# Three expert down-projections per group in split f32r passes

## The edit

For experts 3, 4 and 5 of groups 1 to 7 the float32 down-projection becomes three f32r passes into the same bank. ScalarE rounds `h_gated` to `gated_hi` after the gelu of the next expert, VectorE subtracts to get `gated_lo`, and the parts of the three weights are made once, in groups 0 and 1.

```diff
+            def gated_high(g, i):
+                k = E * g + MIDDLE[i]
+                act.wait_ge(h_gated_ready, k + 1)
+                if g >= 2:
+                    act.wait_ge(down_mm, k - E + 1)
+                nc.scalar.activation(gated_hi[i][:], h_gated[k % NH][:], ACT.Copy).then_inc(gated_hi_ready, 1)
...
                     gelu(g, e)
                     if e == 1 and g >= 1:
                         linear(g - 1)
+                    if e - 1 in MIDDLE and g >= 1:
+                        gated_high(g, MIDDLE.index(e - 1))
+                    if e == 5 and g == 0:
+                        act.wait_ge(down_loaded, 32)
+                        nc.scalar.activation(down_hi[:], w_down[:, SU + MIDDLE[0]:SU + MIDDLE[0] + NM], ACT.Copy)\
+                            .then_inc(down_split, 1)
...
+            def gated_low(g, i):
+                k = E * g + MIDDLE[i]
+                dve.wait_ge(gated_hi_ready, NM * (g - 1) + i + 1)
+                if g >= 2:
+                    dve.wait_ge(down_mm, k - E + 1)
+                tt(gated_lo[i][:], h_gated[k % NH][:], gated_hi[i][:].bitcast(F32), ALU.subtract).then_inc(gated_lo_ready, 1)
...
                 if nxt:
                     chosen_gates(g + 1)
                 expert(g, 5)
+                gated_low(g, 0)
                 if nxt:
                     gates_out(g + 1)
                 expert(g, 6)
+                gated_low(g, 1)
+                gated_low(g, 2)
                 expert(g, 7)
...
             def expert_down(g, e):
                 k = E * g + e
+                if g >= 1 and e in MIDDLE:
+                    i = MIDDLE.index(e)
+                    pe.wait_ge(down_split, 2)
+                    pe.wait_ge(gated_hi_ready, NM * (g - 1) + i + 1)
+                    nc.tensor.matmul(ACC[:], down_hi[:, i, :], gated_hi[i][:], start=False, stop=False)
+                    nc.tensor.matmul(ACC[:], down_lo[:, i, :], gated_hi[i][:], start=False, stop=False)
+                    pe.wait_ge(gated_lo_ready, NM * (g - 1) + i + 1)
+                    nc.tensor.matmul(ACC[:], down_hi[:, i, :], gated_lo[i][:], start=False, stop=False)\
+                        .then_inc(down_mm, 1)
+                    return
                 pe.wait_ge(h_gated_ready, k + 1)
                 nc.tensor.matmul(ACC[:], w_down[:, SU + e, :], h_gated[k % NH][:], start=False, stop=(e == E - 1))\
                     .then_inc(down_mm, 1)
```

More of the change, by code:

```diff
@@ L19 @@
 KEPT = 128
+MIDDLE = (3, 4, 5)
+NM = len(MIDDLE)
 WF, WI, WH = 0, 1, 2
@@ L55, in build @@
         w_down = sb("w_down", [128, SU + E, 128])
+        down_hi = sb("down_hi", [128, NM, 128], F32R)
+        down_lo = sb("down_lo", [128, NM, 128], F32R)
         w_lin = sb("w_lin", [128, 2 * S])
@@ L116, in build @@
         h_gated = [sb(f"h_gated{p}", [128, N]) for p in range(NH)]
+        gated_hi = [sb(f"gated_hi{p}", [128, N], F32R) for p in range(NM)]
+        gated_lo = [sb(f"gated_lo{p}", [128, N], F32R) for p in range(NM)]
         x2 = sb("x2", [128, N])
@@ L172, in build @@
         expert_mm, gelu_ready, h_gated_ready, down_mm = sem("expert_mm"), sem("gelu_ready"), sem("h_gated_ready"), sem("down_mm")
+        down_split, gated_hi_ready, gated_lo_ready = sem("down_split"), sem("gated_hi_ready"), sem("gated_lo_ready")
         x2_ready = sem("x2_ready")
@@ L742, in routed_low, with down_low @@
                     .then_inc(routed_split, 1)
+            def down_low():
+                dve.wait_ge(down_split, 1)
+                tt(down_lo[:], w_down[:, SU + MIDDLE[0]:SU + MIDDLE[0] + NM], down_hi[:].bitcast(F32), ALU.subtract)\
+                    .then_inc(down_split, 1)
             def mask_gain():
@@ L803, in second_start @@
                 shared(1, 3)
+                down_low()
                 mask_gain()
```

## What the kernel has to compute

```python
h = jax.nn.silu(x_flat @ s_w1[e].T) * (x_flat @ s_w3[e].T)          # 2 shared experts
shared_out = shared_out + h @ s_w2[e].T
...
gates_full = jnp.sum(jax.nn.one_hot(topk_idx, N_EXPERTS, dtype=x.dtype) * gates[..., None], axis=1)
for e in range(N_EXPERTS):                                            # 8 routed experts, all computed
    h = jax.nn.gelu(x_flat @ r_w1[e].T, approximate=False)
    routed_out = routed_out + h @ r_w2[e].T * gates_full[:, e:e + 1]
out = (shared_out + routed_out) / (N_SHARED + TOP_K)
```

## Baseline

| | |
|---|---|
| median of 3 runs | 234.95 us (234.75 to 236.95) |
| the profiled execution, its own time | 234.57 us |
| its span in the profile | 232.8 us |
| TensorE matmuls (PE) busy | 223.8 us, 96% |
| VectorE (DVE) busy | 178.6 us, 77% |
| ScalarE (ACT) busy | 147.5 us, 63% |
| GpSimd (POOL) busy | 45.6 us, 20% |
| share of PE in the chain that ended last | 63% |
| granted TensorE clock | 1.0 of full speed |

### Profiler output for the unedited kernel

One profiled execution on the slowest core, in us unless ns is written; L12 is line 12 of the kernel. 1 busy time (PEld: TensorE's weight loads), 2 busy tenths in 40 slices (PEclk: granted clock), 3 DMA queues, 4 the chain that ended last, 5 costly groups with the idle time before them and its releaser, 6 DMA issues.

```text
span 232.8 us, 2838 instructions
## 1 busy us (share of the span) xinstructions
PE 223.8 (96%) x850; PEld 135.6 (58%) x850; DVE 178.6 (77%) x427; ACT 147.5 (63%) x252; POOL 45.6 (20%) x41
## 2 busy tenths in 40 slices
PE   8899999978989999999999999999999999999994
PEld 8585464553554746557465746557475756475752
DVE  3897989999798957979488957979487967842544
ACT  2877886821967478555878478565878468425741
POOL 0001323622402431032402322023401330000000
PEclk9999999999999999999999999999999999999999
DMA  6970091000460048002720048002630048003811
GB/s 187 341 276 1 11 339 51 0 0 0 140 236 0 13 132 301 2 0 84 262 100 3 1 138 307 0 3 76 226 146 0 0 141 302 5 0 109 309 47 49
DMA packets 10129, 25.25 MB, mean 108 GB/s; under 512 B 1408, under 2 KB 3456, under 8 KB 9984
## 3 DMA queue, kind: packets, MB, share of 16 engines
q1 hardware_dynamic: 9680, 24.78, 30.9%
q10 hardware_dynamic: 432, 0.27, 0.4%
HBM read 22.42 MB, written 2.62 MB: 108 GB/s over the span
## 4 chain that ended last, share of the span: by engine, by line
PE 63%; DVE 21%; DMA 6%; issue 5%; ACT 4%; SPq 1%; DVEq 0%; POOL 0%; ACTq 0%; POOLq 0%
PE bank L1019 16%; PE bank L986 8%; PE bank L885 7%; PE bank L886 7%; PE bank L887 7%; DVE h_gated L653 5%; DMA gates<-gate_dram 3%; PE bank L891 3%; PE bank L913 3%; PE two_banks L913 2%; DMA gate_dram<-gate_T 2%; DVE h_shared L643 2%; PE two_banks L1028 2%; PE two_banks L927 2%; DVE forget_norm L476 2%
## 5 line engine op out<-in xcount | busy, mean ns | idle before, releaser
L1019 PE MATMUL bank<-h_gated,w_down 128*128 128x512 f32 x128 | 62.8, 599 | 1.3 <-DVE h_gated L653 1.0
L885 PE MATMUL bank<-x_hi,w_hi 128*128 128x512 f32 x105 | 58.0, 552 | 0.6 <-DVE h_shared L643 0.6
L346 ACT ACTIVATE bank<-bank 128x512 f32<-128x512 f32 x56 | 32.7, 590 | 25.9 <-PE bank L887 25.3
L653 DVE TENSOR_TENSOR h_gated<-bank,gates 128x512 f32<-128x512 f32 x56 | 37.4, 683 | 12.2 <-ACT bank L346 6.1
L265 ACT ACT_TABLE_LOAD x34 | 43.6, 1283 | 1.3 <-PEq L1147 0.7
L886 PE MATMUL bank<-x_hi,w_lo 128*128 128x512 f32 x105 | 41.7, 397 | 0.0
L887 PE MATMUL bank<-x_lo,w_hi 128*128 128x512 f32 x105 | 41.4, 395 | 0.0
L1019 PEld LDWEIGHTS bank<-h_gated,w_down 128*128 128x128 f32 x128 | 23.4, 189 | 19.0 <-issue 8.9
L335 ACT ACTIVATE silu<-bank 128x512 f32<-128x512 f32 x24 | 14.2, 597 | 28.6 <-PE bank L887 25.7
L986 PE MATMUL bank<-h_shared,w_down 128*128 128x512 f32 x64 | 30.8, 603 | 0.6 <-DVE h_shared L643 0.6
L885 PEld LDWEIGHTS bank<-x_hi,w_hi 128*128 128x128 f32 x105 | 19.8, 188 | 15.4 <-issue 11.2
(11 more groups left out here) (131 smaller groups left out, 297.7 us busy)
## 6 DMA issues: line engine op xcount, KB each, us to landing
gates<-gate_dram SPq DMA_DIRECT2D x32, 512.0 KB, 5.7
out_T<-out_sb SPq DMA_DIRECT2D x7, 256.0 KB, 2.0
x_all<-in_xT SPq DMA_DIRECT2D x1, 1280.0 KB, 8.9
u_in<-in_uD SPq DMA_DIRECT2D x8, 128.0 KB, 3.1
x_all<-in_xT SPq DMA_DIRECT2D x3, 256.0 KB, 4.2
w_raw<-in_r1T SPq DMA_DIRECT2D x1, 512.0 KB, 5.8
w_down<-in_r2T SPq DMA_DIRECT2D x1, 512.0 KB, 6.9
gate_dram<-gate_T SPq DMA_DIRECT2D x8, 64.0 KB
```

What stands on the lines that cost most here:

```text
L346: nc.scalar.activation(UP[e][:], UP[e][:], ACT.Gelu).then_inc(gelu_ready, 1)
L653: tt(h_gated[k % NH][:], UP[e][:], gates[g % 2][:, e * N:(e + 1) * N], ALU.mult).then_inc(h_gated_ready, 1)
L885: nc.tensor.matmul(out, w_hi[:, w, :], hi, start=True, stop=False)
L1019: nc.tensor.matmul(ACC[:], w_down[:, SU + e, :], h_gated[k % NH][:], start=False, stop=(e == E - 1))\
```

## Expected

TensorE was taken to bound the kernel where the change acts, with late low parts from VectorE delaying it: 6 x 1.33 us for groups 1 to 6, less 0.5 us in the last, made +7.5 us, so 242.5 us, range 239 to 245.5.

## Timing with the edit

New time over old: 1.0613, so slower.

| | before | after |
|---|---|---|
| median | 235.0 us (6 runs, 234.73 to 236.95) | 249.55 us (6 runs, 248.01 to 250.46) |
| ratio to before, 95% interval | | 1.0613 (1.0579 to 1.0647) |
| the profiled execution: its own time, span | 234.57 us, 232.8 us | 250.13 us, 248.3 us |
| matmuls (PE) busy | 223.8 us, 96% | 229.2 us, 92% |
| share of PE and of VectorE (DVE) in the chain that ended last | 63%, 21% | 49%, 31% |

What follows compares the result with a forecast made beforehand.

Steps and rivals of the forecast that it cites:

- Three f32r passes take 0.70 us where a float32 product takes 0.86: TensorE's down-projections: three passes of 0.23 us replace one float32 product; 21 of them would save 3.4 us.
- the 0.5 forecast: Last group: no gate work on VectorE there, so it should keep its saving of 0.5 us.
- A subtraction costs VectorE what a product does, and stands in a row that has no idle time: VectorE, behind expert 5's product: about 0.61 us an operation without a wait; first subtraction done at 124.9, last about 126.95 us.
- The rival of a much faster subtraction: VectorE subtracts far quicker than a product reading PSUM; saving stands, 231.6 us; faster by over 1% given chance 0.07.
- TensorE is 1.25 to 1.4 us later in each of groups 1 to 6: TensorE waits for expert 5's late low part, so the next stage starts later; counted as 6 x 1.33 us.
- the 7.5 forecast: Whole kernel: 6 x 1.33 us lateness less 0.5 us in the last group, +7.5 us.
- the next stage held by expert 5's last pass and its low part: Middle group: expert 5's last pass starts only at about 127.0 us, the next stage at 127.2 to 127.35.
- The sum: Whole kernel: 6 x 1.33 - 0.5 = +7.5 us, giving 242.5 us.
- the forecast range: Whole kernel's time: 239 to 245.5 us around the predicted 242.5 us.
- ScalarE's later gelu adds nothing, since TensorE is late too: ScalarE's last gelu and the work after it come about as late as TensorE itself, so nothing is added.
- the 1.6 forecast: ScalarE: three casts of about 0.58 us, each waiting for a product, push its last gelu back some 1.6 us.

## Looking back

### Why the prediction was wrong

The main cause of the 14.55 us is that VectorE delivers the low parts too late, and TensorE stands still ahead of its third pass. With the three subtractions a group left out, casts and passes kept, the kernel took 240.16 us instead of 249.55. The waiting itself, less what the passes save, costs 9.6 us (244.62 us with the waits filled by small matmuls, against 235.06 us before on the same chip); the halved clock that follows the longest waits costs the other 4.9 us (249.55 - 244.62).

- *Three f32r passes take 0.70 us where a float32 product takes 0.86.* Right: in the last group, where nothing waits, the nine passes start 0.23 us apart, and the time from that group's first up-projection to the end fell from 17.87 to 17.33 us, 0.54 us for the 0.5 forecast.
- *A subtraction costs VectorE what a product does, and stands in a row that has no idle time.* Right: 0.678 us on average against 0.683 us, and the starts follow at 0.6 us. The Trainium skill says in "VectorE: DVE Perf Modes", section "The perf-mode tier table (the rule you actually need)", that a float32 operation on two tensors stays at the base rate, also when both lie in SBUF; these two durations agree. The rival of a much faster subtraction did not come true.
- *TensorE is 1.25 to 1.4 us later in each of groups 1 to 6.* This is the step that failed first. In size it held in groups 2, 4 and 5 (1.36, 1.35 and 1.34 us, by the distance from one group's first up-projection to the next one's). Group 3, from which the rows were read, came to 1.69. Groups 1 and 6, with the clock kept up, lost 2.34 and 2.16 us. One group's lateness was taken for that of all six. In group 6 VectorE's first product waited 1.20 us for the gates and came 3.15 us after TensorE's first up-projection, in group 1 it waited 0.39 us for them and came 4.14 us after; in groups 2, 4 and 5 it came 1.97 to 1.98 us after. The kernel before had a like lateness in group 6 (3.22 us), but there TensorE came to the low-rank product, which follows the three down-projections, only 0.55 us later than in group 3. All the waits together, less what the passes save, make 9.6 us for the 7.5 forecast. Where the size came out, there was some luck in it: the forecast had the next stage held by expert 5's last pass and its low part. In group 3 it was the third pass of expert 4 that waited (0.42 us, to 133.40), and expert 5's last pass followed at 134.20 without a wait, as its low part had been ready since 133.95. The two chains happen to end within 0.25 us of each other.
- *The sum had no term for TensorE's clock.* This is what carried the time out of the range. Third passes that started some 2.35 us after the second (1.95 and 1.98 us without a matmul) in groups 1 and 6 were followed by some 7 us at a granted clock of one half, 1.2 GHz, with passes 0.43 us apart; the waits of 0.9 and 1.2 us in groups 2 to 5 were not. With eight small matmuls in each long wait the third pass came just as late, the clock stayed up, groups 1 and 6 were 2.93 and 2.57 us shorter, and the 244.62 us lie inside the forecast range. The f32r passes are not to blame: with float32 products that waited for the same low parts the mean clock was 0.973 to 0.986 in all four executions, and the kernel before, with only a longer wait in groups 1 and 6, had 0.985 to 0.993 in all five (244.30 us). The two speeds are those that the Trainium skill gives in "TensorE: Matmul & The Clock Gate", section "What's actually happening": 1.2 GHz for an idle array and 2.4 GHz for a busy one. The trace has both speeds, with 0.43 and 0.23 us between passes, but here the lower one lasted through some 7 us in which TensorE was busy.
- *ScalarE's later gelu adds nothing, since TensorE is late too.* Right in the kernel as it is: the gelu came 1.58 us later, for the 1.6 forecast, and TensorE's wait for the second residual stayed at a single one of 0.8 us. But TensorE's own lateness hid a second cost: without the subtractions five more waits of 0.8 us came up at the linear product, which needs that residual, and with casts and subtractions made but not used the kernel took 239.94 us, 4.9 us more than before. In the kernel after the two costs did not add up: the wait for the low parts comes first in the group, and behind it the residual was there in time.

What stays open: what decides behind which long wait, and in which execution, the clock falls. In the kernel before, waits of 1.82 and 2.30 us brought it in one execution of four, and one of 3.36 us did not bring it in the execution that was profiled; with float32 products that waited for the low parts, 1.45 us brought it and 1.80 us in the same execution did not. Group 3 lost some 0.34 us more than groups 2, 4 and 5, and VectorE's first product came just that much later there (2.32 us after TensorE's first up-projection, for 1.98); what held that product is not shown. Nor did any run move the first subtraction ahead in VectorE's order: in group 3 the cast that it needs ended at 129.06 us and the subtraction began at 131.28, behind the product of expert 5. How much of the waiting is due to that place, and how much to VectorE's load, is not shown.

### What to carry to other kernels

Faster passes that need an operand from a busy engine are worth only what that engine has to spare between the operand's making and its use; count the operations that stand ahead of it in that engine's own order. Read the lateness in every stage that does the work, the first and the last group above all, and not in one from the middle. And where a change makes TensorE wait amid dense matmuls, ask what the clock does behind the wait and put it into the sum: here it was a third of the loss.

### What was not expected of the hardware

- The granted clock fell to half behind waits of 1.45 to 2.62 us without a matmul, amid stretches in which TensorE was busy throughout, and stayed there for some 3 to 7 us with TensorE busy again (74.4 to 81.2 us in the kernel after).
- Sixteen short matmuls (eight products of ones, 1.95 us in all) in each of the two long waits of the kernel after kept it up: in the profiled execution it was full through both groups, and the mean clock was 0.993 to 0.999, for 0.972 to 0.984 without them.
- The same wait in the same kernel did not always have it: in four executions of the kernel before with waits of about 1.8 and 2.3 us the mean clock was 0.986 once and 1.000 three times. Nor was the longer wait the surer one: within one execution 2.62 us brought the fall and 3.36 us did not.
